# A recurrent block and two attentions: unsplit fp32 products in the first block, and a recurrence taken in pairs

### Which function is being tuned?

```python
# first layer: E, H, L, B = 512, 32, 128 (positions), 16; S = E // H = 16
xm = xa[:, :, None] + sx[:, :, None] * (maa_stack + xxx)     # five mixes
w = jnp.exp(-jnp.exp(time_decay + jnp.tanh(xw @ td_w1) @ td_w2))
r, k, v, g = xr @ Wr.T, xk @ Wk.T, xv @ Wv.T, silu(xg @ Wg.T)

def step(s, rkvw):
    r_t, k_t, v_t, w_t = rkvw
    a = k_t[..., :, None] * v_t[..., None, :]
    out = jnp.einsum('bhi,bhij->bhj', r_t, u * a + s)
    s = a + w_t[..., :, None] * s
    return (s, out)

x1 = x + group_norm(out) * g @ Wo.T
x  = x1 + sigmoid(xr2 @ Wfr.T) * (square(relu(xk2 @ Wfk.T)) @ Wfv.T)

# second layer, twice with weights of its own; 16 heads of 128 each; kv_in is an input
qh, kh, vh = q_in @ wq + bq, kv_in @ wk + bk, kv_in @ wv + bv   # one bias row is appended to kh and vh
x = x + softmax(qh @ kh.T / sqrt(128)) @ vh @ wo + bo
# then a feed-forward part of width 2048 with gelu
```

### What does the change do?

The four input projections, the output projection and the three feed-forward products of the first layer are single fp32 products of unsplit weights and inputs; their splits, on both sides, are gone. So are those for K and V of heads 0 to 11: heads 0 and 1 are made at the outset, 2 to 7 inside the recurrence (1.5 products a step), and 8 to 11 in the rest of the first layer. Their weights have 20 slots of their own, in the ring's raw buffers and in those that hold the high parts later. The first turn makes heads 12 and 13 where it made 10, 11 and 12; every head has a K and V buffer of its own. The recurrence goes through 32 pairs: one inflow of two value columns, two scans, one weighting. The weighting moves from GpSimd to VectorE. V is copied out of the bank by ScalarE for the 12 heads. The lists that say when a weight is split are rewritten.

```diff
+NE = 12
+PRE_SLOTS = 8
+RECUR_HEADS = range(2, 8)
+KV_TURN = (([], [], [], [12], [13]), ([], [22], [], [23], [24]), ([], [], [], [], []))
+KEY_AT = {2 * i: 14 + i for i in range(8)} | {H + 2 * i: 25 + i for i in range(7)}
+VALUE_AT = {g + 1: u for g, u in KEY_AT.items()}
...
+EARLY = ([(("k", 0), 9, 0), (("v", 0), 9, 1)]
+         + [(("r", n, half), 5 + n, half) for n in (W_K, W_V, W_R, W_G) for half in range(2)]
+         + [((kind, pair), pair - 1, half) for pair in range(1, 5) for half, kind in enumerate("kv")]
+         + [(("r", W_O, half), 4, half) for half in range(2)]
+         + [(("r", n, half), n, half) for n in (W_FK, W_FR, W_FV) for half in range(2)]
+         + [(("k", 5), 8, 0), (("v", 5), 8, 1)])
+FIRST_EARLY = 2 * RING
...
+    first_high = {0: "recur", 1: "recur", 2: "wo", 3: "norm2", 4: "fk", 5: "fr"}
+    first_low = {0: "group", 1: "wo", 2: "norm2", 3: "fk", 4: "fr", 5: "fv"}
...
+        whole = [stack.enter_context(nc.sbuf_tensor(f"whole{i}", [P, UNIT], F32)) for i in range(RING)]
+        raw = [stack.enter_context(nc.sbuf_tensor(f"raw{i}", [P, UNIT], F32)) for i in range(RING)]
...
+    def early(unit):
+
+        slot, half, _ = early_at[unit]
+        return early_home[half][slot][:, :]
+
+    def wait_early(pe, unit):
+
+        slot, half, times = early_at[unit]
+        pe.wait_ge(early_sem[half][slot], 16 * times)
...
+    def load_early(sp, n):
+        unit, slot, half = EARLY[n]
+        if n >= FIRST_EARLY:
+            wait_user(sp, [u for u, *at in EARLY if at == [slot, half]][0])
+        sp.dma_start(early(unit), w_in[n]).then_inc(early_sem[half][slot], 16)
...
+    def early_value_out(act, u):
+        act.wait_ge(v_mm, u + 1)
+        nc.scalar.activation(v_s[u // 2][:, u % 2, :], V_B, ACT.Copy).then_inc(v_out, 1)
...
+    def early_key(pe, u, ctx, c):
+
+        unit = ("k", u // 2)
+        if c == 0:
+            wait_early(pe, unit)
+            if u:
+                pe.wait_ge(k_out, u)
+            else:
+                pe.wait_ge(kv_loaded, 16)
+        off = (u % 2) * E + c * P
+        mm = nc.tensor.matmul(K_B, early(unit)[:, off:off + P], ctx[:, c, :], start=c == 0, stop=c == C - 1)
+        if c == C - 1:
+            mm.then_inc(k_mm, 1)
...
+        mm = nc.tensor.matmul(V_B, ctx[:, c, s * L:s * L + L], early(unit)[:, c * 2 * K:c * 2 * K + 2 * K],
+                              start=False, stop=c == C - 1)
+        if c == C - 1:
+            mm.then_inc(v_mm, 1)
...
+    SPREAD_B = [psum[:, i, :].rearrange("p (j t) -> p j t", j=2) for i in (0, 1)]
...
-    READ_LAG = 5
-    OWN_LAG, MEAN_LAG, CENTER_LAG, VAR_LAG = 6, 11, 12, 18
...
+    PC = RS // 2
+    NP = PC * C
+    RECUR_RING = JQ
+    READ_LAG = 4
+    OWN_LAG, MEAN_LAG, CENTER_LAG, VAR_LAG = 4, 7, 7, 11
...
+    RECUR_PRODUCTS = [2 * C * len(RECUR_HEADS) * p // NP for p in range(NP + 1)]
...
-        for n in range(NT):
-
-            pool.wait_ge(scanned, n + 1)
-            nc.gpsimd.tensor_tensor(state(n), state(n), r_t[:, n // RS, :], ALU.mult).then_inc(weighted, 1)
...
+            for kind, head in recur_outs(u):
+                (s.key_out if kind == "k" else s.early_value_out)(act, head)
+        for kind, head in recur_outs(NU):
+            (s.key_out if kind == "k" else s.early_value_out)(act, head)
+        s.split_high(act, "recur", 0)
...
-        def scan(n):
-            dve.wait_ge(inflow_ready, n + 1)
-            if n >= RECUR_RING:
-                dve.wait_ge(read_mm, n - RECUR_RING + 1)
-            nc.vector.tensor_tensor_scan(state(n), decay[:, n // RS, :, :].rearrange("p b t -> p (b t)"),
-                                         ring(inflow, n).rearrange("p b t -> p (b t)"), 0.0, ALU.mult, ALU.add
-                                         ).then_inc(scanned, 1)
+        def inflow_pair(p):
+            c = p // PC
+            dve.wait_ge(first_set, p // 2 + 1)
+            dve.wait_ge(v_spread, p + 1)
+            nc.vector.tensor_tensor(pair_of(inflow, p)[:, :, :, 1:L],
+                                    seqs(k_t, c)[:, :, 0:L - 1].unsqueeze(1).broadcast_to([P, 2, GB, L - 1]),
+                                    SPREAD_B[p % 2].rearrange("p j (b t) -> p j b t", b=GB)[:, :, :, 0:L - 1], ALU.mult
+                                    ).then_inc(inflow_ready, 1)
+
+        def scan_pair(p):
+            dve.wait_ge(inflow_ready, p + 1)
+            if p >= RECUR_RING:
+                dve.wait_ge(read_mm, p - RECUR_RING + 1)
+            for j in range(2):
+                scan = nc.vector.tensor_tensor_scan(pair_of(states, p)[:, j, :],
+                                                    decay[:, p // PC, :, :].rearrange("p b t -> p (b t)"),
+                                                    pair_of(inflow, p)[:, j, :, :].rearrange("p b t -> p (b t)"), 0.0,
+                                                    ALU.mult, ALU.add)
+            scan.then_inc(scanned, 1)
+
+        def weigh_pair(p):
+            dve.wait_ge(scanned, p + 1)
+            nc.vector.tensor_tensor(pair_of(states, p), pair_of(states, p), both(r_t[:, p // PC, :]), ALU.mult
+                                    ).then_inc(weighted, 1)
...
+        for p in range(NP + 2):
+            if p < NP:
+                inflow_pair(p)
+            if 1 <= p <= NP:
+                scan_pair(p - 1)
+            if p >= 2:
+                weigh_pair(p - 2)
...
-        def product(n, kc, c, dst):
-            wp, room, off = s.parts(("r", n, kc // 2)), split_in[n][1], (kc % 2) * PIECE + c * P
-            for i, (a, b) in enumerate(PARTS):
-                mm = nc.tensor.matmul(dst, wp[a][:, off:off + P], room[b][:, kc, :], start=kc == 0 and i == 0,
-                                      stop=kc == C - 1 and i == len(PARTS) - 1)
-            return mm
-
-        def project(n, banks, done, read=None):
+        def project(n, banks, done, ready, above, read=None):
 
             for kc in range(C):
-                s.wait_weights(pe, ("r", n, kc // 2))
-                pe.wait_ge(in_lo, C * n + kc + 1)
+                unit = ("r", n, kc // 2)
+                s.wait_early(pe, unit)
+                pe.wait_ge(ready, above(kc))
                 for c in range(C):
                     if kc == 0 and read is not None:
                         pe.wait_ge(proj_out, read + c + 1)
-                    mm = product(n, kc, c, banks[c])
+                    off = (kc % 2) * PIECE + c * P
+                    mm = nc.tensor.matmul(banks[c], s.early(unit)[:, off:off + P], inputs[n][:, kc, :], start=kc == 0,
+                                          stop=kc == C - 1)
                     if kc == C - 1:
                         mm.then_inc(done, 1)
...
+        def early_head(u):
+            for c in range(C):
+                s.early_key(pe, u, ctx, c)
+            for c in range(C):
+                s.early_value(pe, u, ctx, c)
+
+        def early_product(n):
+
+            head, at = RECUR_HEADS[n // (2 * C)], n % (2 * C)
+            (s.early_key if at < C else s.early_value)(pe, head, ctx, at % C)
...
         average(T_MEAN_B, x, None, t_mean)
+        for c in range(C):
+            s.early_key(pe, 0, ctx, c)
         average(T_VAR_B, t_sq, t_squared, t_var)
-        keep_clock(10)
+        for c in range(C):
+            s.early_value(pe, 0, ctx, c)
+        early_head(1)
...
+        for p in range(NP + READ_LAG):
+            if p < NP:
+                if p >= 2:
+                    pe.wait_ge(inflow_ready, p - 1)
                 else:
-                    pe.wait_ge(diag_ready, n + 1)
-                sel = sel_v[:, n % RS, :]
-                nc.tensor.matmul(SPREAD_B[n % 4], sel, v_s[0][:, n // RS, :], start=True, stop=False)
-                nc.tensor.matmul(SPREAD_B[n % 4], sel, v_s[1][:, n // RS, :], start=False, stop=True).then_inc(v_spread, 1)
-            if n >= READ_LAG:
-                c, j = divmod(n - READ_LAG, RS)
-                if n == READ_LAG:
+                    pe.wait_ge(diag_ready, 2 * p + 2)
+                for j in range(2):
+                    sel = sel_v[:, p % PC * 2 + j, :]
+                    nc.tensor.matmul(SPREAD_B[p % 2][:, j, :], sel, v_s[0][:, p // PC, :], start=True, stop=False)
+                    mm = nc.tensor.matmul(SPREAD_B[p % 2][:, j, :], sel, v_s[1][:, p // PC, :], start=False, stop=True)
+                mm.then_inc(v_spread, 1)
+                for n in range(RECUR_PRODUCTS[p], RECUR_PRODUCTS[p + 1]):
+                    early_product(n)
...
+                pe.wait_ge(weighted, p - READ_LAG + 1)
+                for j in range(2):
+                    mm = nc.tensor.matmul(READ_B[c % 2], sel_r[:, 2 * q + j, :], pair_of(states, p - READ_LAG)[:, j, :],
+                                          start=q == 0 and j == 0, stop=q == PC - 1 and j == 1)
+                mm.then_inc(read_mm, 1)
...
-        s.key(pe, 0)
         gn_average(C - 1)
-        s.value(pe, 0)
+        for c in range(C):
+            s.early_key(pe, 8, ctx, c)
         gn_variance(C - 1)
```

(187 more changed lines are left out.)

246 lines of the change are left out of this document (76 added, 170 removed).

### Where does the old version spend its time?

One profiled execution on the slowest core, in us unless ns is written; L12 is line 12 of the kernel. 1 busy time (PEld: TensorE's weight loads), 2 busy tenths in 40 slices (PEclk: granted clock), 3 DMA queues, 4 the chain that ended last, 5 costly groups with the idle time before them and its releaser, 6 DMA issues.

```text
span 527.0 us, 8340 instructions; the slowest of 8 cores (520.4 to 527.0 us)
## 1 busy us (share of the span) xinstructions
PE 453.9 (86%) x3130; PEld 410.2 (78%) x3130; DVE 357.5 (68%) x661; ACT 250.0 (47%) x569; POOL 47.1 (9%) x69
## 2 busy tenths in 40 slices
PE   7769978677777897979999999978999999759996
PEld 5447877455544786879989999977899999749996
DVE  3585676999999478684676675755676675364453
ACT  3435561000000635582575765754676665446562
POOL 0000002555555000000000000000000000000000
PEclk9755989999999999999999999999999999998899
DMA  8960232000000223342434443434053443513301
GB/s 221 343 209 1 103 138 81 0 1 0 2 1 0 81 81 119 121 161 82 158 121 125 156 158 122 164 119 160 15 188 121 160 159 104 179 40 111 131 2 40
DMA packets 16360, 56.31 MB, mean 107 GB/s; under 512 B 2112, under 2 KB 2496, under 8 KB 16192
## 3 DMA queue, kind: packets, MB, share of 16 engines
q1 hardware_dynamic: 16320, 55.78, 31.3%
HBM read 55.25 MB, written 0.52 MB: 106 GB/s over the span
## 4 chain that ended last, share of the span: by engine, by line
PE 55%; DVE 23%; issue 11%; ACT 8%; DMA 1%; POOL 1%; DVEq 0%; SPq 0%; ACTq 0%
PE psum L1270 12%; PE psum L1216 11%; DVE w_lo L235 7%; PE psum L322 7%; PE psum L304 6%; PE psum L821 5%; DVE r_inflow L731 4%; PE psum L1233 2%; ACT w_hi L230 2%; PE psum L1252 2%; PE psum L850 1%; PE psum L889 1%; PE psum L1242 1%; PE psum L1297 1%; PE psum L1302 1%
## 5 line engine op out<-in xcount | busy, mean ns | idle before, releaser
L235 DVE TENSOR_TENSOR w_lo<-raw,w_hi 128x1024 fp32r<-128x1024 f32 x96 | 113.8, 1218 | 26.2 <-ACT w_hi L230 26.0
L230 ACT ACTIVATE w_hi<-raw 128x1024 fp32r<-128x1024 f32 x96 | 96.9, 1053 | 0.0
L1216 PE MATMUL psum<-a_h_hi,w_hi 128*128 128x256 f32 x192 | 56.4, 294 | 6.3 <-DVE a_h_lo L239 5.7
L1270 PE MATMUL psum<-a_c_hi,w_hi 128*128 128x256 f32 x192 | 57.3, 298 | 1.5 <-DVE a_c_lo L239 1.2
L1216 PE MATMUL psum<-a_h_hi,w_lo 128*128 128x256 f32 x192 | 55.2, 287 | 0.0
L1216 PE MATMUL psum<-a_h_lo,w_hi 128*128 128x256 f32 x192 | 55.0, 287 | 0.0
L1270 PE MATMUL psum<-a_c_lo,w_hi 128*128 128x256 f32 x192 | 54.8, 285 | 0.0
L1270 PE MATMUL psum<-a_c_hi,w_lo 128*128 128x256 f32 x192 | 54.7, 285 | 0.0
L1046 ACT ACTIVATE a_prob<-psum,a_neg_max 128x128 f32<-128x128 f32 x64 | 23.0, 364 | 51.2 <-DVE a_neg_max L1125 51.2
L1216 PEld LDWEIGHTS psum<-a_h_hi,w_hi 128*128 128x128 f32 x192 | 37.6, 196 | 8.5 <-issue 6.1
L304 PE MATMUL psum<-kv_hi,w_hi 128*128 128x256 f32 x128 | 39.4, 308 | 0.7 <-DVE w_lo L235 0.5
(11 more groups left out here) (176 smaller groups left out, 1145.5 us busy)
## 6 DMA issues: line engine op xcount, KB each, us to landing
raw<-in_weights SPq DMA_DIRECT2D x96, 512.0 KB, 4.1
r_sel_r<-in_sel_r SPq DMA_DIRECT2D x1, 1024.0 KB, 19.9
x<-in_x SPq DMA_DIRECT2D x1, 512.0 KB, 5.1
r_m<-in_sel_v SPq DMA_DIRECT2D x1, 512.0 KB, 6.5
r_k_t<-in_sel_v SPq DMA_DIRECT2D x1, 512.0 KB, 7.8
r_gate<-in_ctx SPq DMA_DIRECT2D x1, 512.0 KB, 11.2
out<-x SPq DMA_DIRECT2D x2, 256.0 KB, 2.1
r_mix<-in_mix SPq DMA_DIRECT2D x1, 320.0 KB, 4.5
```

The lines of the kernel that those rows point to most:

```text
L230: nc.scalar.activation(w_high[n % RING][:, :], raw[n % RING][:, :], ACT.Copy).then_inc(w_hi, 1)
L235: nc.vector.tensor_tensor(w_low[n % RING][:, :], raw[n % RING][:, :], w_high[n % RING][:, :].bitcast(F32), ALU.subtract).then_inc(w_lo, 1)
L1216: mm = nc.tensor.matmul(dst, wp[a][:, off + c * P:off + c * P + P], src[b][:, c, :], start=c == 0 and i == 0, stop=c == C - 1 and i == len ...
L1270: mm = nc.tensor.matmul(out_bank(c), wp[a][:, PIECE + c * P:PIECE + c * P + P], src[b][:, :], start=False, stop=last and c % 2 == 1 and i ...
```

### What were the times without the change?

| | before |
|---|---|
| median of 2 runs, us | 538.18 (529.77 and 546.59) |
| profiled execution, us | 528.75 |
| its span on the slowest core (core 7), us | 527.0 |
| spans of the 8 cores, us | 520.4 to 527.0 |
| mean granted TensorE clock of the cores | 0.945 to 0.959 |
| TensorE products / weight loads busy, us | 453.9 / 410.2 |
| VectorE busy, us | 357.5 |
| ScalarE busy, us | 250.0 |
| GpSimd busy, us | 47.1 |
| weight differences (L235), VectorE, x96 | 113.8 us, mean 1218 ns |
| weight roundings (L230), ScalarE, x96 | 96.9 us, mean 1053 ns |

### What was expected?

The prediction took TensorE to bound the outset's projections and VectorE the recurrence. Gains of 2 us (outset), 10 (recurrence), 21 (up to the first attention head) and 3 (attention) sum to 36, from 530 to 494 us, range 480 to 509.

### Faster or slower?

New time over old: 0.9537, so faster.

| | before | after |
|---|---|---|
| median, us | 529.71 (10 runs) | 504.73 (11 runs) |
| ratio, 95% interval | | 0.9537 (0.9516 to 0.9558) |
| profiled span, us | 527.0 | 502.3 |
| TensorE products busy, us | 453.9 | 453.6 |
| VectorE / ScalarE busy, us | 357.5 / 250.0 | 302.5 / 218.0 |

The kernel is 4.6% faster. TensorE is as busy as before, in a span 25 us shorter.

What follows compares the result with a forecast made beforehand.

Steps and rivals of the forecast that it cites:

- Main cause: Between recurrence and first attention head (172 to 260 us): fewer heads' products and fewer weight differences on the chain; gain 21 us.
- The terms of the 21 us: Products of 8 heads shrink to 4, three in the turn to two; about 10 us of differences go; projections add 4.
- Prices of products: On TensorE, four fp32 products take 1.73 us against 1.43 for 12 rounded; a projection grows from 5.7 to 6.9 us.
- Recurrence: VectorE sets its pace; a pair takes 2.38 us, 76 us for 32, against 86.5; gain 10 us.
- The way to the other side: Scans stay at 1.12 us without GpSimd, recurrence 104 us, gain behind it halves: about 536 us; chance of slower 0.03.
- Outset: Up to 85 us: splits leave the mixes, projections become TensorE-bound, head 1's K, V come before the first product; gain 2 us.
- Attention loses one head: 3 us: The 267 us of attention behind the changed part lose one head's K and V; gain 3 us.

### Why was the prediction right in direction and range, and eleven microseconds too low?

The prediction was 494 us (480 to 509) and the kernel took 504.7. Of the 36 us forecast, 25 came. Stages below are given for core 7, the slowest before and after, and where the cores differ, as the median of the eight.

**Main cause, right in its place, its size partly by luck.** The prediction put the largest part, 21 us, on the stretch between the recurrence and the first attention head, where TensorE would have fewer heads to make. The rest of the first layer went from 74.38 to 54.44 us. With K and V of heads 2 to 7 put back behind the recurrence, and all else as after the change, that stretch took 75.64 us and the kernel 527.58, beside 527.97 for the kernel before. So the outcome comes from 48 products (1.5 for each of the 32 pairs, not for each of the 64 steps) that fit into TensorE's idle time while VectorE sets the recurrence's pace: it takes 77.01 us with them and 77.00 without. In that run, one execution, the unsplit products and the paired recurrence stood, and brought nothing on balance. That the unsplit form is what lets the heads go there, since a split would need a VectorE that is full, is argued and wasn't run.

The terms of the 21 us were off in both directions. Ten heads, not eight, stood between the recurrence and the first turn (the stage has 120 products each for K and V, 12 a head), and four stand there now. At 1.43 us for 12 rounded products and 1.73 for four fp32 ones, the prediction's terms as it gave them add to 18 us; with ten heads they make 24. The head fewer in the first turn gave nothing: from its first mean to its first normalised block the turn took 9.81 us before and takes 10.06. Up to the end of the first attention's first query, about where the prediction cut, the gain is 19.4 us.

**Prices of products, right.** Four fp32 products were put at 1.73 us, 0.43 each against 0.36 for one three-part product, so that a projection grows to 6.9 us. It takes 6.91. TensorE's part of a pair was put at 2.0 us; it was busy 68.84 us over 32 pairs, 2.15 each, and fits as was said.

**Recurrence, right in total, its reason only in part.** The prediction put a pair at 2.38 us, from a scan of 0.68 us once GpSimd no longer runs beside it. It takes 2.36, with scans of 0.67. The stage gained 9.4 us, where 10 were forecast: 32 x 2.36 is 75.5, and six own-term sums and group means of about 0.4 us, which weren't counted, stand between the pairs. The way to the other side that it named, scans that stay at 1.12 us without GpSimd, didn't occur; its terms for that case make 533.5 us (530 - 2 + 17.5 - 12), where it wrote 536. But with the weighting given back to GpSimd in pairs a pair took 2.48 us, and the stage 79.3 by the median of the cores, against 86.3 before and 76.9 after. Pairing brought some 7 of the 9.4 us, and the weighting's move the other 2.4. One multiplication of a pair covers one of its scans (1.40 us) and leaves the other at 0.66.

How GpSimd holds up a scan shows in a multiplication of the kernel before and the scan that was issued at 87.06 us beside it:

```profile
86.91 0.72 POOL L480 TENSOR_TENSOR r_sx<-r_sx,r_r_t 128x256 f32<-128x256 f32 x1 [86.07 <-DVE r_sx L647]
```

The multiplication ran until 87.63 us, and the scan, of two SBUF inputs, ended at 88.18. The Trainium skill, page "SBUF — State Buffer", section "Who interferes with whom", states that a VectorE instruction with two SBUF inputs contends with a GpSimd instruction that reads SBUF, that the lock is exclusive, and that the order of issue decides who waits. The trace agrees within 0.15 us: 87.63 and a scan's 0.68 us make 88.31.

**Outset, the step that failed most by the median of the cores.** Forecast was a gain of 2 us; core 7 lost 1.3, and the median core 4.5 (81.7 to 86.2 us), a miss of 6.5. The prediction named K and V of head 1 ahead of the first mixing product and gave them too small a price. Head 0 waits 4.1 us for its weights, with the norm's variance queued behind it, head 1 waits 3.5 us for ScalarE, and the first mixing product starts at 28.4 instead of 19.1 us. With both heads moved into the recurrence, and ten idle products in their place as before, it started at 18.6 us, the median outset took 77.1 us, and the kernel took 496.7.

**Attentions, missed too.** The prediction's "Attention loses one head: 3 us" became a loss of 3.3 on core 7, counted from the first turn's mean, and of 0.7 by the median. The head fewer is worth about 1 us and not 3: from the row maximum of head 16 to that of head 31 core 7 took 82.0 us before and 80.9 after. And the new order of the weight lists splits the second attention's first query so late that TensorE idles 5.36 us ahead of it, not 2.06; its 12 products then take 2.93 us at the lower clock level, where such a group takes 1.41 at the higher. With that split made earlier the wait fell to 2.06 us and the second attention to 95.57 us on a core whose clock held, against 98.60. The kernel's time didn't clearly move (502.1 to 504.7 us): on five cores the clock fell in the last heads. Before, the second attention took 95.86 us on core 7, where the clock held, but six of the other cores had that fall; from its first normalised block to the mean behind it, the median core took 99.5 us before and 99.3 after. So the late split cost what the head fewer and a clock that held gave back. What the 0.6 us come from that the last feed-forward part lost on core 7 stays open.

On core 7 the terms add up: +1.3 - 9.4 - 19.9 + 3.3 = -24.7 us, the spans' difference; forecast were -2, -10, -21 and -3.

### What carries over to other kernels?

Look for a stage whose pace another engine sets, and move work there that depends on nothing in between; its price in the new place can be zero, and is read by taking it out again. Work placed at the very start pays for its transfers and for every engine that its results pass through, even if it fills an engine that seems idle. When lists of what is loaded and split when are rewritten, read the waits of every stage that the lists feed, also where no computation changed. Compare stages on all cores and not on the slowest alone: in one execution of the kernel before, the outset was 77.8 to 85.5 us long.

### What did the runs show of the hardware?

The granted clock can part between cores within one execution of one program. In the last heads of the second attention it fell on six of the eight cores in the kernel before and on none in the kernel after. With the weighting back on GpSimd it fell on two, with the 48 products behind the recurrence on four, with heads 0 and 1 inside the recurrence too on two, and with the second attention's query split earlier on five. In that last run it was 0.76 over 12.4 us on core 2 and 1.00 over 10.8 us on core 7, where TensorE was busy 7.2 of the 10.8 us, in short groups with gaps between. The fall cost that attention 1.8 us: 101.0 against 99.2 with the late split, 97.9 against 96.1 with the early one. What decides on which core it falls isn't shown.

A scan of 256 columns takes as long as an elementwise product of 512 columns: 0.67 us each on VectorE. The Trainium skill, page "DVE: opcode table, instruction layouts, handler registers and perf-mode slots", section "6. Datapath and trigger behaviour", says that the built-in scan runs at half throughput; these two durations agree.
